# Eight list scatters of a pass: two groups between the divisions, or one group behind the fourth

## The diff under test

The two calls of `scatter_rows` leave their places behind the first and the second image's division and stand together behind the fourth image's, in front of `rows_scattered`. The number of scatters, their order and what they move stay.

```diff
@@ -704,16 +704,14 @@
                 normalise(g, 0)
                 if prepare:
                     power(g, 0, 0, 1, ln["a"]["ve"], ln["a"]["rstd"])
-                if g:
-                    scatter_rows(g - 1, 0)
                 normalise(g, 1)
                 if prepare:
                     power(g, 0, 4, 5, a_v3, a_r2)
-                if g:
-                    scatter_rows(g - 1, 1)
                 normalise(g, 2)
                 normalise(g, 3)
                 if g:
+                    scatter_rows(g - 1, 0)
+                    scatter_rows(g - 1, 1)
                     rows_scattered(g - 1)
                 power(g, 1, 0, 1, ln["f"]["ve"], ln["f"]["rstd"], (0, 2), 0)
                 if prepare:
```

## The computation

```python
h = concat([tokens(x), txt], axis=1)                   # (32, 114, 256)
h = h + attn(layernorm(h))                             # softmax(q k / 8) v, rope on q and k
xf = layernorm(h)
weights, idx = gate(xf)                                # two of 16 experts for each token
y = sum over the two: weight * (silu(xf We1 + be1) * (xf We3 + be3)) We2 + be2
out = h + y + shared(xf)
```

## The kernel as it stood

| | before |
|---|---|
| median of three runs | 999.9 us |
| the profiled execution | 999.89 us, span 998.1 us |
| TensorE busy | 826.4 us (83%) |
| VectorE, ScalarE, GpSimd busy | 709.9 us (71%), 419.3 us (42%), 454.1 us (45%) |
| scores of the first image begin, two passes in a row | 530.91 and 619.60 us |
| scatters (L695) | 64, 73.1 us busy |
| heads' projection of the first image (L1586), ahead of the second image's transposes | from 553.12 us, 2.83 us |
| granted clock of TensorE, 547 to 553 us | 0.57 |
| granted clock of TensorE, 553 to 620 us | 1.00 |

### Its profile

How to read it: one execution, slowest core, us unless ns; L and a number is a source line. 1 busy time by engine, 2 the same in 40 slices (tenths; PEclk the granted TensorE clock), 3 DMA queues, 4 the chain that set the end, 5 groups by cost and what they waited for, 6 DMA issues and landing times.

```text
span 998.1 us, 22065 instructions
## 1 busy us (share of the span) xinstructions
PE 826.4 (83%) x7394; PEld 614.7 (62%) x7394; DVE 709.9 (71%) x2068; ACT 419.3 (42%) x1568; POOL 454.1 (45%) x451
## 2 busy tenths in 40 slices
PE   5679789889988988998898899889888339999940
PEld 3445776667577667766765776677577226666620
DVE  4767778687777867787787778677653627777746
ACT  4442842662374256327525631752553014334310
POOL 0327434752573365347436543743552124444430
PEclk9979999999989989998998999899989659999975
DMA  9423000100010010001001100100110454444489
GB/s 370 175 77 138 2 17 4 42 22 20 21 44 8 13 41 23 20 20 44 1 20 34 30 20 20 40 6 1 33 32 7 131 147 147 137 146 141 144 302 358
DMA packets 40125, 74.84 MB, mean 75 GB/s; under 512 B 8528, under 2 KB 28368, under 8 KB 39504
## 3 DMA queue, kind: packets, MB, share of 16 engines
q1 hardware_dynamic: 23384, 42.85, 12.9%
q0 software_dynamic: 9600, 17.93, 5.7%
q10 hardware_dynamic: 7032, 12.65, 3.9%
HBM read 44.48 MB, written 28.89 MB: 74 GB/s over the span
## 4 chain that ended last, share of the span: by engine, by line
PE 65%; DVE 15%; ACT 6%; issue 5%; DMA 4%; POOL 3%; SPq 2%; ACTq 0%; DVEq 0%; POOLq 0%
PE ps L1513 13%; PE ps L1586 9%; PE ps L1731 6%; PE ps L1551 5%; PE ps L1575 5%; PE ps L1524 5%; PE ps L1637 4%; ACT vp_space L824 4%; PE ps L1744 4%; PE ps L1609 4%; PE ps L1561 3%; DVE probT_space L1090 3%; POOL vp_space L687 2%; DVE smax L1077 2%; DMA rope_space<-expert_results 2%
## 5 line engine op out<-in xcount | busy, mean ns | idle before, releaser
L824 ACT ACTIVATE vp_space<-ps,smax 114x114 f32<-114x114 f32 x512 | 173.0, 391 | 74.8 <-DVE smax L1077 74.8
L687 POOL TENSOR_TENSOR vp_space<-vp_space,srec 114x456 f32<-114x456 f32 x128 | 123.7, 995 | 128.3 <-DVE srec L1084 128.1
L1513 PE MATMUL ps<-xT,w_parts 128*128 128x456 f16 x768 | 158.7, 360 | 5.7 <-DVE xT L1053 4.6
L677 POOL TENSOR_TENSOR qk_space<-qk_space,rope_space 128x456 f32<-128x456 f32 x64 | 73.6, 1150 | 168.3 <-DVE rope_space L1065 168.2
L824 ACT ACTIVATION_READ_ACCUMULATOR vp_space<-ps,smax 114x1 f32 x512 | 124.3, 243 | 0.0
L1513 PEld LDWEIGHTS ps<-xT,w_parts 128*128 128x128 f16 x768 | 74.1, 99 | 76.2 <-issue 10.0
L748 POOL DMA_INDIRECT expert_results<-qk_space,e_id x72 | 69.0, 959 | 91.3 <-DVE qk_space L1439 79.8
L1586 PE MATMUL ps<-w_parts,oT 128*114 128x256 f16 x768 | 91.5, 276 | 6.6 <-ACT probT_space L836 5.8
L695 POOL DMA_INDIRECT expert_lists<-rows,row_of x64 | 73.1, 1142 | 47.9 <-DVE tables L1245 26.3
L1077 DVE TENSOR_REDUCE smax<-ps 114x4 f32<-114x456 f32 x128 | 72.0, 624 | 31.9 <-PE ps L1551 31.9
L1561 PE MATMUL ps<-first,vp_space 114*114 114x114 f32 x512 | 71.3, 271 | 27.5 <-DVE probT_space L1090 20.1
(11 more groups left out here) (196 smaller groups left out, 1459.8 us busy)
## 6 DMA issues: line engine op xcount, KB each, us to landing
vp_space<-expert_lists SPq DMA_DIRECT2D x72, 144.5 KB, 2.3
w_space<-in_w_all SPq DMA_DIRECT2D x8, 512.0 KB, 13.2
w_space<-in_w SPq DMA_DIRECT2D x1, 4096.0 KB, 12.4
qk_space<-expert_results SPq DMA_DIRECT2D x8, 456.0 KB, 7.1
rope_space<-expert_results SPq DMA_DIRECT2D x8, 456.0 KB, 9.9
qk_space<-in_patches SPq DMA_DIRECT2D x9, 384.0 KB, 13.1
h<-in_txt SPq DMA_DIRECT2D x8, 308.0 KB
sums_without_experts<-h ACTq DMA_DIRECT2D x8, 308.0 KB
```

The source lines that it names most:

```text
L677: rope_sum.by(nc.gpsimd.tensor_tensor(t[:, 0, :], t[:, 0, :], other[:, 0, :], ALU.subtract))
L687: s_norm.by(nc.gpsimd.tensor_tensor(p, p, srec[0:N, b % 2, r, :].unsqueeze(2).to_broadcast([N, 4, N]), ALU.mult))
L824: last = nc.scalar.activation(prob[0:N, b % 2, r, j, :], ps[0:N, bank, j * N:(j + 1) * N], ACT.Exp, bias=smax[0:N, b % 2, r, j:j + 1], acc ...
L1513: last = nc.tensor.matmul(ps[:, bank, 0:GT], wqk[:, wp, kc, which, half, j * 128:(j + 1) * 128], xT[:, xp, kc, :], start=(kc == 0 and (wp, ...
```

## A guess before measuring

Each pass was taken as a ring of in-order engines whose length TensorE, 83% busy, sets. The sum was 999.9 + 73 (seven passes' delay) + 9 (lower clock) = 1,082 us, range 1,064 to 1,096.

## Measured

Change in run time: +9.1%.

The kernel after the change takes 1,090.4 us (median; 1,088.9 to 1,094.8) against 999.9 us: the ratio is 1.0908, with a 95% interval of 1.0864 to 1.0951. The profiled execution took 1,094.8 us, 4.4 us above the median; its span is 1,093.0 us. A ratio leaves out the executions that took more than 1.5% longer than the fastest of their kernel.

The account below looks back on a forecast made before the run.

Parts of the forecast that it names:

- Freeing GpSimd for the second image's division wins nothing: Second division starts about a microsecond sooner, but its transposes wait behind the heads' projection on TensorE: no gain.
- Eight scatters take 11.4 us and the last lands 3.6 us after its issue: GpSimd behind the fourth division: eight scatters at 1.42 us each, then the landing, before the 0.7 us power may start.
- The write of the rows moves by 13.9 us: VectorE's write to the scattered rows, held by the landing and the power, moves from 576.55 to about 590.4.
- TensorE is 10.4 us late at the fourth image's projection: Splitting the fourth image's heads comes 11.7 us late, less 1.3 us of lead; TensorE's nearly gapless stream recovers nothing.
- the 2.15 us of its idleness: VectorE's earlier waits of 1.47 and 0.68 us, which it was to win back after the later write.
- The lead of 1.3 us: The fourth image's heads were split at 583.33, 1.3 us ahead of the projection at 584.67 that needs them.
- queued work to hide the rest behind: Opposite case: TensorE's queued work hides the wait and the earlier second division shortens the ring, about 995 us; faster 0.02.
- The clock costs 1 to 1.5 us a pass: After some 9 us of idleness TensorE runs at the lower clock for a few microseconds; 9 us in all.
- Seven passes cost 10.5 us each, and the clock on top: Seven passes send lists of a pass before them: 7 x 10.5 = 73 us, plus 9 us for the clock.

## Afterwards

### Why the prediction was right in its mechanism and some 8 us low

Forecast were 1,082 us, with a range of 1,064 to 1,096; 1,090.4 were measured. The main cause of the 90 us is that VectorE may write the new rows only behind GpSimd's eight scatters, which read the old ones from the same buffer, behind their landing and behind a power that GpSimd computes after it. So TensorE waits 8.7 us for the rows in a usual pass and 12.0 us in the last: 65.2 us in all against 0.7 us before. The projection of the fourth image's heads behind the wait, at the lower clock in seven passes, adds 13.5 us (33.1 us for its seven against 7 x 2.79). That it is these two gates and no cost of the group itself was shown: with the power put in front of the scatters alone the kernel took 1,084.0 us, with a second buffer of rows alone 1,069.2 us, with both 1,012.4 us (993.6 to 1,018.9), and with the same group of eight behind the second division 1,005.7 us.

Step by step, as the prediction put it:

- *Freeing GpSimd for the second image's division wins nothing.* Held. That division begins 11.1 us behind the first, against 12.7 before, and GpSimd stands 4.2 us for VectorE's reciprocals ahead of it; but from the first division to the second image's values a pass takes 23.5 us at a granted clock of 0.85, against 23.4 us at the same clock before. Where it takes 22.1 us, the granted clock is 0.92.
- *Eight scatters take 11.4 us and the last lands 3.6 us after its issue.* Held: 524.59 to 535.94 us is 11.35, and the landing came 3.77 us after the last issue began.
- *The write of the rows moves by 13.9 us.* Held within 0.3 us: it began 0.8 us after the fourth division's end before, and 15.0 us after it now, 14.2 us later.
- *TensorE is 10.4 us late at the fourth image's projection.* Held: the projection began 4.42 us after the start of the last attention product before and 14.82 us after it now, 10.40 us later. That it fits so closely is in part luck: the write came 0.3 us later than forecast, and VectorE won back some 2.6 us instead of the 2.15 us of its idleness, partly because its split of the heads took 1.16 instead of 1.41 us. The lead of 1.3 us was used up as forecast, and TensorE, idle for 8.7 us, had no queued work to hide the rest behind.
- *The clock costs 1 to 1.5 us a pass.* Too small: the granted clock was 0.52 in the 6 us behind the wait, which is the lower level, 1.2 GHz, and the 24 matmuls took 4.67 us instead of 2.79, 1.9 us. In seven passes that is 13.5 us where 9 us were forecast. With 40 matmuls put into the wait they took 2.80 us again in five of seven passes, and the kernel took 1,080.0 us.
- *Seven passes cost 10.5 us each, and the clock on top.* Here the sum was mis-sized. Three passes grew by 10.5 to 10.7 us with the clock term already in it (88.6 to some 99.2 us), because their first part (from the first division to the second image's values), at a granted clock of 0.92 against 0.85, took 1.1 to 1.3 us less; the first pass with scatters, whose first part ran at 0.85 against 0.92 and took 0.9 us more, grew by 12.7 us. The last pass, counted like the others, grew by 15.8 us: it has no projections of a next pass, so TensorE comes to the wait earlier and stands 12.0 us. Two passes grew by 13.8 and 13.9 us; in each of them a 4 us stretch away from the wait ran at a granted clock of 0.57.

That stretch in the first of the two (its us, busy us of TensorE's matmuls and weight loads, VectorE, ScalarE and GpSimd with the instructions of each, granted clock, DMA share, GB/s):

```profile
609.00:613.00 4.00, 3.89 (x38) 3.64 (x39) 2.54 (x11) 1.06 (x2) 2.17 (x3) 0.57 0.00 0
```

In the profiled execution the seven passes add 87.7 us. Another 7.2 us lie where nothing was moved: before the passes (1.7), in the first pass, which has no scatters (3.5), and behind the passes (2.0). This execution is also 4.4 us above the kernel's median. The first pass shows 0.85 in its head where the execution before showed 1.00. Why the clock falls in one pass's head and not in another's was not tried.

The rule of the Trainium skill ("TensorE: Matmul & The Clock Gate", section "Part 1: The HAM clock gate") that the lower clock is the state at rest and that activity releases it agrees with the traces but for one pass: 0.52 behind 8.7 us of idleness, 1.00 from 548 to 580 us, and, with the wait filled, the projection at its 2.80 us in five of seven passes. In the last pass TensorE still waited 5.2 us, but in one other the projection took 4.45 us though the wait was filled. The Trainium skill's page "DMA: Bandwidth & Descriptors" (section "Anatomy of one DMA — SWDGE (gpsimd) path") says that the fixed cost of such a transfer is mostly the wait for the completed write, not the setup. The trace agrees in kind, with 1.1 us of issue and 2.8 us behind it. Its fit, about 2.0 us and the bytes at 436 GB/s, would give 2.3 us by my estimate for the 132 KB of one scatter (114 rows of 1,156 bytes); the measured 3.6 us (median of 64) decides.

### What to carry to other kernels

Before a transfer is moved to a quieter place in an engine's order, look at what stands behind it on that engine and at who must wait for the buffer that it reads: the price is the latest of the two, less the slack that the other engines have there. When two gates hold the same instruction, opening one shows little (6 and 21 of 90 us here, the 6 hardly clear of the runs' spread), and only opening both tells what they cost together. Slack taken from the timeline, instruction by instruction, gave the delay to 0.1 us here, with errors of 0.3 and 0.4 us that cancelled; the first and the last pass of a loop need a sum of their own.

### What the runs showed of the hardware

VectorE's write of the rows (two operations of 114x256) takes 2.3 us when GpSimd's rotary sums run beside it, and 0.74 us when GpSimd issues scatters instead: with both gates open the first write took 0.74 us beside scatters and the second 2.40 us beside the sums, the reverse of the order before (2.33 and 0.73 us). The Trainium skill ("GPSIMD Engine Reference", section "1. Specifications") names SBUF interfaces that GpSimd shares with VectorE, with contention for some VectorE instructions; the two durations agree with that. Back-to-back scatters cost GpSimd 1.42 us each, and a landing took 3.6 us in the median of 64 (3.4 the shortest), in groups of four as in groups of eight.
